# Two layers of a decoder on 8 cores: six stage blocks joined into two, with loads, VectorE work and PSUM banks rearranged

### Which function is being tuned?

```python
x = layernorm(x + L0_attn(x))          # mamba scan: in-projection, conv 3, silu, 16 states x 512 channels
x = layernorm(x + L0_xattn(x))         # 4 token experts, chosen by token id // (12500 // 4); weights are ctx_2048
x = layernorm(x + L0_ffn(x))           # "thought": LN of the last token, 4 steps of LN, gelu(t @ d1) @ d2
#   out = x + sigmoid(x @ gate_w + gate_b) * (thought @ bc_w + bc_b); out = LN(out) * out_gamma + out_beta
x = layernorm(x + L1_attn(x))          # SSD: 64 heads of 64, 8 groups, conv 4, gated RMS norm, out-projection
x = layernorm(x + L1_xattn(x, ctx))    # 16 query heads, 4 KV heads of 128, RMS norm and RoPE, softmax over 512 keys
x = layernorm(x + L1_ffn(x))           # top 2 of 8 experts (176 wide) and a shared expert of 4 x 176, sigmoid-gated
```

### What does the change do?

- The stages return their programs, and two groups of three stages run as one block each. Inside a group there is no barrier; a stage waits for `x_feat_ready` (and the parts) of the norm before. One barrier is left between the thought and the SSD.
- Start: `w_in` is loaded in four parts with a semaphore each, the second parts (`w_dt`, ids, positions, `d2_w`) later. Softplus starts from |x| that ScalarE takes from PSUM; the masks are computed after the scans; the split of beta and its column product move from the experts to the mamba stage.
- The mamba output product finishes tile 0 first, and the norm adds and takes statistics tile by tile.
- Experts: cosine is the sine of a quarter turn minus the absolute reduced angle, so one reduction serves both, and its pieces stand between the products of the experts. Tile 1, which holds the last token, is finished and normalised first; tile 0 is added, and its factor and its transpose are done inside the thought stage.
- Thought: x + beta is made by TensorE in PSUM; the low parts of the K/V weights are made by VectorE in the four steps. Each 1/sqrt has one VectorE instruction less.
- SSD: the sums of squares of the added tiles go ahead of the last pair's; the context K/V product of head 0 moves behind the output product, head 3 into the attention stage; no idle products.
- Attention: the own half of `feat` is made by TensorE, by a product with identity times half; the split into parts is moved to the attention stage; the own half of `tok` is taken behind the heads; two of the three batches of factors use PSUM for scratch.
- Mixture of experts: four banks for gate and up instead of two, and the sigmoid as 1/(1+exp(-x)), with the table of silu brought in after it.

```diff
-def run_stage(nc, stage, sh, io):
+GROUPS = [(stage_mamba, stage_token_experts, stage_thought), (stage_ssd, stage_attention, stage_moe)]
+def run_group(nc, group, sh, io):
+    before = nc.snapshot_sems()
+    sh.came = None
+    programs = [stage(nc, sh, io) for stage in group]
+    with nc.Block() as block:
+        @block.sync
+        def _(sp):
+            for p in programs:
+                p.run(sp, "sync")
...
     nc.clear_and_free_semaphores(nc.allocated_since(before))
     nc.all_engine_barrier()
@@ rsqrt_seed @@
-    link(v.tensor_scalar(bits.bitcast(I32), half.bitcast(I32), 1, None, ALU.logical_shift_right))
-    link(v.tensor_scalar(out.bitcast(I32), bits.bitcast(I32), -1, magic, ALU.mult, ALU.add))
+    link(v.tensor_scalar(out.bitcast(I32), half.bitcast(I32), -0.5, float(magic), ALU.mult, ALU.add))
@@ PostNorm @@
+    def add_up(self, v, link, t):
+        tok, sh = self.x.tok, self.sh
+        v.wait_ge(self.y_ready, self.order.index(t) + 1)
+        link(v.tensor_tensor(tok[:, t, :], tok[:, t, :], sh.psum[:, self.banks[t], 0:DM], ALU.add))
+        link(v.bn_stats(sh.stats[:, t, :], tok[:, t, :]))
+        link(v.bn_aggr(sh.mean_var[:, t, :], sh.stats[:, t, :]))
@@ mamba, sync and tensor @@
-            sp.dma_start(w_in[:, :, 0:MI], io["m_w_in"][:, :, 0:MI]).then_inc(w_loaded, 16)
+            load_in(0)
             sp.dma_start(small[:, :], io["m_small"]).then_inc(small_loaded, 16)
+            load_in(1)
             sp.dma_start(w_x[:, :, :], io["m_w_x"]).then_inc(wx_loaded, 16)
+            load_in(2)
+            load_in(3)
...
-            norm.tensor(pe, busy=(20, 8), spare=DT_IN + 1)
+            column_product(pe, triples(psum, th.BIAS, FH // P), th.d1, th.beta_parts, FH // P, KC)
...
+            norm.tensor(pe, busy=(6, 8), spare=DT_IN + 1)
@@ experts @@
-            for t in range(NT):
+            for t in norm.order:                      # (1, 0)
...
-            norm.tensor(pe, busy=(8, 8), spare=BANKS - 1)
+            norm.turn(pe, norm.order[0])
...
                 v.tensor_tensor(hid[:, j, :], hid[:, j, :], psum[:, j % BANKS, 0:TOK], ALU.mult).then_inc(hid_done, 1)
-                if j == len(steps) // 2 - 1:
-                    sh.rope.reduce(v, link, False)
-            sh.rope.reduce(v, link, True)
+                if j == 0:
+                    rope.angles(v, link)
+                elif j in (1, 2):
+                    rope.turns(v, link, j - 1)
+                elif j in (3, 4, 5):
+                    rope.remainder(v, link, j - 3)
+                elif j == 6:
+                    rope.clamp(v)
...
+            norm.add_up(v, n_link, last)
+            rsqrt_on_vector(v, n_link, sh.rstd[:, last:last + 1], sh.mean_var[:, last, 1:2], sh.tmp(1), LN_EPS)
+            norm.normalise(v, last, sh.rstd[:, last:last + 1])
+            norm.add_up(v, n_link, norm.order[1])
@@ thought @@
+            pe.wait_ge(came.x_feat_ready, 1)
             sums(total, last).then_inc(summed, 1)
...
+            v.wait_ge(sh.rope.made, 8)
+            v.wait_ge(sh.kv_hi_made, 1)
...
+                part = slice(i * cut, (i + 1) * cut)
+                v.tensor_tensor(kv_lo[:, part], w_kv[:, part], kv_hi[:, part], ALU.subtract).then_inc(kv_lo_made, 1)
@@ SSD, tensor @@
-                    context.tensor(pe, range(HEADS_FIRST))
                     sum_squares()
...
-            context.tensor(pe, range(HEADS_FIRST, KVH))
-            norm.tensor(pe, busy=(6, 8), spare=BC)
+            context.tensor(pe, range(HEADS_TURNED))   # 3
+            norm.tensor(pe)
@@ attention @@
+            def turn_own():
+                pe.wait_ge(came.normed, NT)
+                pe.wait_ge(sh.half_ident_made, 1)
+                for c in range(KC):
+                    for t in range(NT):
+                        mm = pe.matmul(psum[:, OWN, c * P:(c + 1) * P], x.tok[:, t, c * P:(c + 1) * P], sh.half_ident[:, t, :],
+                                       start=t == 0, stop=t == NT - 1)
+                mm.then_inc(own_mm, 1)
...
-            take_own()
-            for g in range(KVH):
+            rotate_ctx(0)
+            came.split(v)
+            for g in range(1, KVH):
                 rotate_ctx(g)
@@ mixture of experts @@
+        RING = 4
-                    if exists(2):
-                        pe.wait_ge(hid_done, e - 1)
+                    if exists(RING):
+                        pe.wait_ge(hid_done, e - RING + 1)
...
-            act.activation(share[:, NE:NV], logit[:, NE:NE + 1].broadcast_to([P, NSH]), ACT.Sigmoid).then_inc(r_act, 1)
+            act.activation(share[:, NE:NV], minus_gate[:, 0:1].broadcast_to([P, NSH]), ACT.Exp).then_inc(r_act, 1)
+            sh.bring_in(act, ACT.Silu)
```

More of the change, by code:

```diff
@@ L53, with __init__, sync, gpsimd @@
 VOCAB, NEX = 12500, 4
+class Programs:
+    def __init__(self):
+        self.of = {}
+    def sync(self, program):
+        self.of["sync"] = program
+    def gpsimd(self, program):
+        self.of["gpsimd"] = program
+    def tensor(self, program):
+        self.of["tensor"] = program
+    def scalar(self, program):
+        self.of["scalar"] = program
+    def vector(self, program):
+        self.of["vector"] = program
+    def run(self, engine, name):
+        if name in self.of:
+            self.of[name](engine)
 class Link:
@@ L218, in vector @@
             v.tensor_tensor(self.x.lo[part], self.x.feat[part], self.x.hi[part], ALU.subtract).then_inc(self.lo_ready, 1)
+    def vector(self, v, add=None, one_by_one=False):
+        sh, tok, n = self.sh, self.x.tok, self.x.n
+        link = Link(v, self.link)
+        if one_by_one:
+            for t in self.order:
+                self.add_up(v, link, t)
+        else:
+            for t in range(n):
+                v.wait_ge(self.y_ready, t + 1)
+                link.mark(add(t) if add else v.tensor_tensor(tok[:, t, :], tok[:, t, :], sh.psum[:, self.banks[t], 0:DM], ALU.add))
+            for t in range(n):
+                link.wait(but=n - 1)
+                link.mark(v.bn_stats(sh.stats[:, t, :], tok[:, t, :]))
+            for t in range(n):
+                link.wait(but=n - 1)
+                link.mark(v.bn_aggr(sh.mean_var[:, t, :], sh.stats[:, t, :]))
+            link.wait()
+        rsqrt_on_vector(v, link, sh.rstd[:, 0:n], sh.mean_var[:, 0:n, 1], sh.tmp(n), LN_EPS)
+        for t in range(n):
+            self.normalise(v, t, sh.rstd[:, t:t + 1])
     def tensor(self, pe, busy=(0, 0), spare=None):
@@ L224, in tensor, with turn, wait_feat, wait_parts @@
         for t in range(self.x.n):
[L225 to L229, removed]
-        self.sh.keep_clock(pe, spare, busy[1])
+            self.turn(pe, t)
+        self.sh.keep_clock(pe, spare, busy[1])
+    def turn(self, pe, t):
+        pe.wait_ge(self.normed, self.order.index(t) + 1)
+        for c in range(KC):
+            mm = pe.transpose(self.sh.psum[:, self.banks[t], c * P:(c + 1) * P],
+                              self.x.tok[:, t, c * P:(c + 1) * P], self.sh.ident[:, :])
+        mm.then_inc(self.turned, 1)
+    def wait_feat(self, eng):
+        eng.wait_ge(self.x_feat_ready, self.x.n)
+    def wait_parts(self, eng):
+        eng.wait_ge(self.lo_ready, self.x.n)
     def scalar(self, act):
         for t in range(self.x.n):
[L234 to L237, removed]
+            self.take(act, t)
+    def take(self, act, t):
+        act.wait_ge(self.turned, self.order.index(t) + 1)
+        act.activation(self.x.feat[:, :, t * P:(t + 1) * P],
+                       self.sh.psum[:, self.banks[t], 0:DM].rearrange("p (c n) -> p c n", c=KC),
+                       ACT.Copy).then_inc(self.x_feat_ready, 1)
 def columns(table):
@@ L311, in stage_mamba @@
         HO = FH // P
-        w_kv, kv_hi, kv_lo = (w[:, :, :, :].rearrange("p c g n -> p (c g n)") for w in [sh.attention.kv] + sh.attention.kv_parts)
+        w_kv, kv_hi = (w[:, :, :, :].rearrange("p c g n -> p (c g n)") for w in [sh.attention.kv] + sh.attention.kv_parts[:1])
         def piece_at(q):
@@ L593, in _ @@
                     read_out(n - 1)
+            masks.compare(v, link)
             for h, part in enumerate(HALVES):
@@ L598, in _ @@
                                 ALU.mult).then_inc(y_gated, 1)
+            masks.part(v, link)
             v.wait_ge(sums_made, HO)
             v.tensor_scalar(th.d2_mean[:, :], th.d2_mean[:, :], 1.0 / DM, None, ALU.mult).then_inc(means_made, 1)
-            norm.vector(v)
+            norm.vector(v, one_by_one=True)
             v.wait_ge(means_made, 1)
+            v.wait_ge(bias_mm, 1)
+        sh.came = norm
+        return block
 ROPE = HD // 2
@@ L657, in look_up, with angles @@
-    def look_up(self, act, cosine):
-        act.wait_ge(self.reduced, 2 if cosine else 1)
-        angle = self.arg if cosine else self.rem
-        act.activation(angle[:, :, :], angle[:, :, :], ACT.Sin).then_inc(self.looked_up, 1)
+        self.quarter = sb("r_quarter", [P, 1])
```

(104 more changed lines are left out.)

434 lines of the change are left out of this document (248 added, 186 removed).

### Where does the old version spend its time?

The page is one execution under the profiler, slowest core; times in us unless marked ns, Lnnn a source line. Parts: engine busy times, 40 slices in busy tenths (PEclk is TensorE's granted clock), DMA queues, the critical chain, the costliest instruction groups (busy, mean ns, idle before and its releaser), DMA issues. The chain is left out here.

```text
span 438.9 us, 7089 instructions; the slowest of 8 cores (433.5 to 438.9 us)
## 1 busy us (share of the span) xinstructions
PE 367.0 (84%) x2396; PEld 286.4 (65%) x2396; DVE 296.3 (68%) x787; ACT 242.0 (55%) x545; POOL 182.2 (42%) x156
## 2 busy tenths in 40 slices
PE   5956987898869849879798889899988699998894
PEld 4642322386757637668687778788885488976673
DVE  0489999848955662999688787765379896414213
ACT  1699767402010105774868868967536388972320
POOL 0049999907310001476677686674202431000000
PEclk8895999999975558969899999999999989999997
DMA  7679100006920003633154734453008840000000
GB/s 187 213 240 325 12 0 1 0 1 180 327 90 3 2 1 87 187 91 90 32 146 120 145 109 133 98 136 79 2 2 247 237 109 3 0 1 0 1 1 13
DMA packets 27209, 40.07 MB, mean 91 GB/s; under 512 B 16044, under 2 KB 16972, under 8 KB 26061
## 3 DMA queue, kind: packets, MB, share of 16 engines
q1 hardware_dynamic: 27173, 39.62, 32.6%
HBM read 37.83 MB, written 0.21 MB: 87 GB/s over the span
## 5 line engine op out<-in xcount | busy, mean ns | idle before, releaser
L1709 DVE SCALAR_TENSOR_TENSOR s_acc<-psum,s_conv,s_acc 128x255 f32<-128x255 f32 (+2 forms) x96 | 38.8, 474 | 12.9 <-ACT s_acc L1540 12.6
L329 POOL TENSOR_TENSOR m_drive<-m_dtu,m_b_all 128x1024 f32<-128x1024 f32 x15 | 36.3, 2428 | 26.6 <-DVE m_dtu L562 26.6
L448 PE MATMUL psum<-m_read,ident 128*128 128x512 f32 x64 | 35.1, 677 | 11.9 <-DVE m_read L586 11.9
L575 DVE TENSOR_TENSOR_SCAN m_state<-psum,m_drive 128x1024 f32<-128x1024 f32 x16 | 36.5, 2283 | 1.0 <-ACT psum L505 1.0
L1473 PE MATMUL psum<-s_ring_out,s_yg 128*128 128x256 f32 x128 | 31.3, 389 | 2.8 <-DVE s_yg L1764 2.8
L177 PE MATMUL psum<-ones 128*128 128x128 f32 x198 | 28.1, 304 | 6.4 <-DVEq L1126 5.2
L505 ACT ACTIVATE psum<-m_dt,m_a 128x255 f32<-128x255 f32 x64 | 26.6, 462 | 11.1 <-DVE m_state L575 11.1
L177 PEld LDWEIGHTS psum<-ones 128*128 128x128 f32 x198 | 26.7, 218 | 7.9 <-DVEq L1126 6.0
L448 PEld LDWEIGHTS psum<-m_read,ident 128*128 128x128 f32 x64 | 11.9, 206 | 27.2 <-DVE m_read L586 16.9
L1473 PEld LDWEIGHTS psum<-s_ring_out,s_yg 128*128 128x128 f32 x128 | 23.8, 193 | 6.1 <-issue 3.3
L1391 PE MATMUL psum<-x_feat,s_ring_in 128*128 128x256 f32 x96 | 25.0, 407 | 0.0
(11 more groups left out here) (381 smaller groups left out, 1082.3 us busy)
## 6 DMA issues: line engine op xcount, KB each, us to landing
s_ring_in<-in_s_w_in SPq DMA_DIRECT2D x32, 256.0 KB, 3.8
x_w_gu<-in_x_w_gu SPq DMA_DIRECT2D x1, 4224.0 KB
s_ring_out<-in_s_w_out SPq DMA_DIRECT2D x16, 256.0 KB, 4.3
x_w_dn<-in_x_w_dn SPq DMA_DIRECT2D x1, 2112.0 KB
f_d_w<-in_f_d_w SPq DMA_DIRECT2D x2, 1024.0 KB, 9.3
m_b_all<-m_bc_dram SPq DMA_DIRECT2D x4, 512.0 KB, 7.0
s_w_bc<-in_s_w_bc SPq DMA_DIRECT2D x1, 2048.0 KB, 10.7
a_w_q<-in_a_w_q SPq DMA_DIRECT2D x1, 2048.0 KB, 16.9
```

What stands on the lines that cost most here:

```text
L329: return eng.tensor_tensor(drive[:, n % SLOTS, :, :], dtu[:, :, :], b_all[:, n, :].unsqueeze(1).broadcast_to([P, MC, TOK]), ALU.mult)
L448: mm = pe.matmul(psum[:, Y + h, :], sh.ident[:, :], read[:, n % 2, part, :].rearrange("p m n -> p (m n)"), start=False, stop=n == MS - 1, ...
L575: v.tensor_tensor_scan(flat(state, n % SLOTS), decay, flat(drive, n % SLOTS), 0.0, ALU.mult, ALU.add).then_inc(scan_done, 1)
L1709: ins = v.scalar_tensor_tensor(out=dst[:, f, back:SEQ], in0=bank(b)[:, f, 0:SEQ - back], scalar=k.conv[:, row, SK - 1 - back:SK - back], i ...
```

### What were the times without the change?

| what | value |
|---|---|
| median of 3 runs | 441.05 us (440.25 to 462.31) |
| the profiled execution's own time | 440.63 us |
| its span, slowest core | 438.9 us (cores 433.5 to 438.9) |
| PE, DVE, ACT, POOL busy | 84%, 68%, 55%, 42% |
| mean granted TensorE clock of this core | 0.909 |
| granted clock, 88 to 121 us / 132 to 165 us / 220 to 360 us | 1.00 / 0.50 / 0.99 |
| DMA share, 0 to 11 us / 33 to 44 us / 121 to 165 us | 0.76 / 0.99 / 0.19 and less |
| busy in 132 to 143 us: PE, DVE, ACT | 9.93, 6.60, 0.63 us of 11 |

### Did it help?

The kernel now needs 3.4% less time.

| what | before | after |
|---|---|---|
| median of all executions | 440.9 us | 425.88 us |
| lowest | 440.25 us | 424.82 us |
| span of the profiled execution, slowest core | 438.9 us | 424.4 us |
| cores of that execution | 433.5 to 438.9 us | 421.3 to 424.4 us |
| mean granted TensorE clock of the cores | 0.909 to 0.931 | 0.856 to 0.863 |

The changed kernel takes 0.9658 of the time of the kernel before, 95% interval 0.9634 to 0.9682: 3.4% faster, about 15 us. It leaves out executions in which some cores were much longer at a lower clock (462.31 us is one of before, 446.36 us one of after).

A forecast was written before the change was run, and what follows sets the result against it. No single engine was taken to bound the kernel; short chains at the stage joins set the gain. The terms summed to 22.3 us, taken as 21 for waits on displaced work, giving 420 us, range 412 to 428 us.

The forecast's parts named there:

- Joins pay for the gain: At the stage joins one short chain runs at a time, so time taken from it comes off the end almost in full.
- Mamba end and experts, 10.5 us forecast: Expert masks to the thought's first product: masks about 2 us earlier, down products at once, thought's start at 113 to 114 us.
- Start, 2.5 us: TensorE's first product waits for all of w_in until 8.88 us; a quarter arrives about 2.5 us sooner, the chain follows.
- Thought, 1.5 us: Inside the thought stage, the shorter roots give 1.5 us.
- SSD, 1.5 us faster: SSD end: squares reach VectorE sooner, without head 0 ahead and with half the sums made early, 1.5 us.
- To the first K/V product of x, 3.5 us with the rotations behind it: From x_feat at 326.06 to the first attention product at 329.17 us, then own half and rotations: 3.5 us.
- the last join: The last join between stages, ahead of the mixture of experts, gives 1 us.
- Mixture of experts, 1.8 us: Four banks fill the 2.19 us in which TensorE waits for the router: 1.8 us.
- The way in which it could have ended slower: Idle products cut, clock 0.50 through experts and attention: some 22 us more, 442 us; slower given 0.01, within 2% 0.04.

### Why was the prediction right, and which steps of it missed?

The prediction was 420 us with a range of 412 to 428 us, and the kernel took 425.88 us instead of 440.9 us. The direction and the range held. The main cause of the 15 us is the one it named: waits and work at the joins of the stages were on the chain that sets the end, and the change shortens that chain, by 22.4 us in seven stretches of the slowest core. What it missed is that TensorE's granted clock fell from about 1.00 to 0.81 in the SSD, and that this took 7 to 9 us back. The measured time is near the upper end of the range, and nothing in the sum stood for this loss: that the range still covered it is in part luck.

**Joins pay for the gain: right.** With the SSD near the full clock in both, the changed kernel without the 13 idle products ahead of the SSD took 418.64 us, 22 us below the 440.9 us of before, where leaving out the same products gained nothing. With a barrier put back behind every stage as well it took 425.44 us. So some 7 us are barriers (5 us where barriers were put back and the idle products kept, cores at the same clock compared), and about 15.5 us the work that was reordered inside the stages.

**Mamba end and experts, 10.5 us forecast: too small.** The trace has 13.0 us from the first driven state to the thought's first product, of which 3.7 us lie ahead of the expert masks (some 2 us of forecast). From the expert masks to that product 25.4 us became 16.1 us: the 32 down products run from 101.75 us without a wait (before, 24 of them started only at 111.28 us, behind the reduction of the angles), tile 1 is normalised while tile 0 is multiplied, and the barrier is gone.

**Start, 2.5 us: too large.** The prediction has TensorE wait for all of w_in; the kernel before loads the first half of it for that product, and the change cuts this half in four. The first product started 3.1 us sooner, but the next slices of w_in came one by one, the third after a wait of 1.94 us. The first driven state was 1.5 us sooner.

**Thought, 1.5 us: missed, 0.1 us.** VectorE's shorter root is there, but TensorE now also adds x and beta between the steps. The rows of the changed kernel in the second step (start us, us):

```profile
123.95 1.22 PE L1149 MATMUL psum<-x_tok,ident 128*128 128x256 f32 x2
...
124.20 0.08 DVE L1263 DVE_READ_ACCUMULATOR f_dots<-f_hid,f_d_mean 128x1 f32 x1
...
124.96 0.43 PE L971 MATMUL psum<-f_dot,ones 128*128 128x1 f32 x2
```

The dot product is ready at 124.28 us, but the sum over partitions starts at 124.96 us, behind the new product, at a clock of 0.50. Before, it started at 139.84 us, 0.06 us after its input. From one step to the next it is 6.16 us instead of 6.24 us.

**SSD, 1.5 us faster: the step that failed.** The prediction let the SSD's pairs "stay as they are" and looked for a lower clock only in experts and attention. But the stage took 156.0 us instead of 148.7 us in the slowest core. In one execution of a kernel that differs from the changed one only in when GpSimd spreads D, cores 0 and 1 ran the SSD at 0.81 in 155.2 us and cores 2 to 7 at about 1.00, core 6 in 146.2 us. The output product took 436 and 379 ns, VectorE's work the same time. So the loss is TensorE's clock and not moved work. In those six cores at the full clock the SSD was 0.1 to 2.6 us shorter than in the same cores of the kernel before, 1.7 us in the mean, so the forecast of 1.5 us would have stood.

The Trainium skill, "TensorE: Matmul & The Clock Gate", section "Seeing it yourself", describes a peak-current limiter that takes a die to 13/16 of the clock, a third state beside half and full; a budget of 1.95 GHz follows for dense work on all cores. The level agrees, 13/16 being 0.8125 and the rows 0.81; the budget agrees with the changed kernel's trace only, since in the kernel before all eight cores ran the same stage at 1.00 from 215 to 300 us. That this limiter is what set the 0.81 is not shown by a run. The Trainium skill also says there that a whole die falls together; the rows of this case differ: cores 0 and 1 alone had 0.855 over the execution, and cores 2 and 3 of the same die 0.92.

**What lets the SSD fall to 0.81: settled in part.** What changed it was the clock at which TensorE enters the stage. The table has every kernel that was run, the duration of the SSD's first products in the profiled execution (the same in all eight cores within 6 ns), and in how many pairs of neighbouring cores both had a mean clock below 0.89 over an execution. Such a mean says that the pair was held lower, not where; in the profiled executions it was in the SSD.

| kernel | first products of the SSD | pairs below 0.89 |
|---|---|---|
| before | 379 ns | 12 of 60 |
| before, without the 13 idle products | 634 ns | 1 of 16 |
| changed | 379 ns | 17 of 20 |
| changed, D spread earlier by GpSimd | 379 ns | 11 of 20 |
| changed, barriers back | 379 ns | 18 of 24 |
| changed, a pause of 8 us ahead of the SSD | 634 ns | 0 of 16 |
| changed, without the 13 idle products | 634 ns | 1 of 16 |
| changed, barriers back, without them | 634 ns | 0 of 16 |

Of the changed kernel and its variants, those that entered at 1.00 had 46 of 64 pairs held lower, and those that entered at 0.50 had 1 of 48. Two different edits did this, a pause (427.78 us, 2 us above the changed kernel) and leaving out the idle products (418.64 us). Neither GpSimd's added work nor the missing barriers are needed for the fall, as both were put back and it stayed; with GpSimd's work put back it was seen in fewer pairs, and that stays open. Entering at 0.50 has a price of its own: the stage took about 150 us, against 146.1 to 147.5 us in the cores that entered at 1.00 and weren't held lower.

Why the kernel before is mostly spared with the same idle products and the same entry at 1.00 stays open. The traces have one hint. In three profiled executions, of the changed kernel, with barriers back and with the spreading of D moved, and in the one of before, there are 16 pairs of neighbouring cores (0 and 1, 2 and 3 and so on). In 8 of them both cores reached the SSD's first product within 1.2 us of each other, counted from each core's own start, and 6 of those were limited, all 4 of the changed kernel among them; of the other 8 none was. So the change may matter by bringing neighbours into step. The starts of the cores against each other are not known, the bound of 1.2 us was chosen after the numbers were seen (two pairs at 1.3 us were free), and no run set this distance on purpose: it is argued, not shown.

**To the first K/V product of x, 3.5 us with the rotations behind it: right in sum, wrong in place.** From the sums of squares to that product 10.8 us became 11.05 us. Three heads of the context stand between the output product and the transposes in both kernels. Their first product, the next idle product or transpose behind them and the transposes, before:

```profile
319.81 0.47 PE L122 MATMUL psum<-a_w_kv_hi,a_ctx_hi 128*128 128x256 f32 x1
...
324.30 1.50 PE L177 MATMUL psum<-ones 128*128 128x128 f32 x12
325.64 0.60 PE L227 MATMUL psum<-ident,x_tok 128*128 128x128 f32 x4
```

and after:

```profile
313.19 0.78 PE L165 MATMUL psum<-a_w_kv_hi,a_ctx_hi 128*128 128x256 f32 x1
...
319.09 0.70 PE L295 MATMUL psum<-ident,x_tok 128*128 128x128 f32 x4
```

The idle products went (1.3 us), and from `feat` to the first product of x 3.1 us became 2.5 us. But the last output product and the three heads took 8.3 us instead of 6.1 us: the granted clock was 0.81 there, and 0.55 from 312 to 316 us, where it was 1.00 before. So the fall of the clock took about 2 us here too. What the barrier had cost came back in the attention: from that product to the router's product 73.1 us became 67.5 us. Forecast were 4.5 us with the last join, measured 5.3 us.

**Mixture of experts, 1.8 us: near, 2.4 us.** The four banks let TensorE project while the router is computed, and its wait for the first product of VectorE (2.19 us before) is nearly gone.

**The way in which it could have ended slower** was a clock at 0.50 through experts and attention, because idle products were cut there, for some 22 us (a price that the prediction gives without a working). It didn't happen: in core 6 of the changed kernel the experts ran at 1.00 from 88 to 109 us and the attention at 1.00 from 320 to 400 us. The clock was the right thing to worry about, but the stage, the level and the cause were not: the loss came at 0.81 in the SSD, behind idle products that were kept.

### What carries over to other kernels?

Take the gain of removed waits from the stretches between fixed products, and read the granted clock of every long dense stage in all cores, before and after: here 22.4 us were taken off and 7.3 us lost in a stage that the change hardly touched. A level of 0.81 on some pairs of cores only is the same program at another clock, and one execution with both levels prices it without any further run. Idle products that keep the clock up ahead of a dense stage are worth leaving out once as a trial: that one line was worth 7 us here in the changed kernel, and nothing in the kernel before. Count the cores or pairs at each clock too: the slowest core's time was the same (425.07 and 425.88 us) where 11 and 17 of 20 pairs were held lower.

### What did the runs show of the hardware that was not expected?

- A third level of the granted clock, 0.81, held through most of the SSD in the whole chip (in core 6 of the changed kernel from about 160 to 320 us, with 0.60 from 175 to 180 us and 0.55 from 312 to 316 us), or in single pairs of neighbouring cores. The attention behind it ran at 1.00 again in the same cores.
- The level costs a dense stage less than its ratio: 155.2 us against 146.2 us is 6%, where the clock differs by 19%, since TensorE was busy 81.9 us of 90 at 1.00 and 89.5 us of 90 at 0.81. Waits take up the rest.
- The pair, not the die, showed the same clock: 0.855 and 0.854 for cores 0 and 1, 0.921 and 0.922 for cores 2 and 3 in one execution.
- The four kernels whose SSD began at 0.50 (first products of about 634 ns) had 2 of 64 pairs of cores held lower; three versions of the changed kernel that began at 1.00 (379 ns) had 46 of 64, and the kernel before, which also began at 1.00, 12 of 60.
